# First two layers of an eight-layer kernel by halves of the tokens and without barriers, the first attention begun inside the layer before it, and the latent stage in another order

## What was changed

- Layers 0 and 1 work by halves of 4 tiles, and the two drains with barriers between the three stages are gone; engines wait for the parts of the weights by semaphore instead. The clearing of VM on GpSimd stands ahead of the first norm, and the tanh of the gates ahead of the first copy on ScalarE.
- In layer 1 the moments of q are taken from PSUM, with the bias added to the mean. Scaling and squares of q go in four pieces, the last square on VectorE. The scores and the eight largest of tile 0 come before the reciprocal norms. The gelu is done after tile 0's exponentials. GpSimd forms the pair weights of tile t-1 ahead of the product of tile t.
- While layer 1 ends, VectorE takes the moments for layer 2's norm, ScalarE normalises tiles 0 to 3, TensorE projects the keys of tiles 0 and 1 and turns tiles 0 to 3. Tiles 4 to 7 follow inside the attention's steps 2 and 3, as does the product for the experts' output bias, which stood at the start of the third stage.
- In the latent stage the norm of half 1 is turned before the output product of half 0, and the two idle products between are gone; `up3` and `down3` of half 0 are put in smaller portions between the steps of half 1's attention; the last idle products are two instead of four, and half 0's last addition to x comes after that of half 1's attention.

```diff
-        LAYERS = (0, 1, 2)
+        LAYERS = (0,)
...
+        def half_rstd_pool(g, n, j):
+            half = slice(4 * j, 4 * j + 4)
+            g.wait_ge(var_ready, 2 * n + j + 1)
+            g.tensor_scalar(shifted[:, half], MV[:, half, 1], EPS, None, ALU.add).then_inc(own_pool, 1)
+            g.wait_ge(own_pool, 2 * n + j + 2)
+            g.tensor_tensor(rstd[:, half], shifted[:, half], minus_half[:, 0:4], ALU.pow).then_inc(std_ready, 1)
...
+        def half_moments_vector(v, o, j):
+            for t in range(4 * j, 4 * j + 4):
+                o.mark(v.bn_stats(STATS[:, t, :], x_tile(t)))
+            o.settle()
+            for t in range(4 * j, 4 * j + 4):
+                ins = v.bn_aggr(MV[:, t, :], STATS[:, t, :])
+            ins.then_inc(var_ready, 1)
+
+        def half_scaled_vector(v, n, j):
+            v.wait_ge(std_ready, 2 * n + j + 1)
+            for t in range(4 * j, 4 * j + 4):
+                v.tensor_scalar(h_tile(t), x_tile(t), MV[:, t, 0:1], rstd[:, t:t + 1], ALU.subtract, ALU.mult)\
+                    .then_inc(normed, 1)
+
...
         def l0x_vector(v, o):
             v.wait_ge(in_x, 16)
-            norm_vector(v, o, x_tile, h_tile, 0, meanwhile=lambda: context_mean_vector(v, o))
+            for j in range(2):
+                half_moments_vector(v, o, j)
+            context_mean_vector(v, o)
+            for j in range(2):
+                half_scaled_vector(v, 0, j)
             v.wait_ge(gate_ready, 1)
             for j in range(2):
                 v.wait_ge(l0_out, j + 1)
-                add_to_x(v, 0, j, bank[2 + j][:, :])
+                o.link(add_to_x(v, 0, j, bank[2 + j][:, :]))
+                half_moments_vector(v, o, j)
+                if j == 0:
+                    v.wait_ge(in_pack[1], 16)
+                    v.tensor_tensor(keysq, W("pk_keys"), W("pk_keys"), ALU.mult).then_inc(pk_keys, 1)
 
...
+            for j in range(2):
+                context_rows_tensor(pe, j)
+                half_turn_tensor(pe, 0, j)
+                if j == 1:
+                    l0x_half_tensor(pe, 0)
...
         def l0f_vector(v, o):
-            norm_vector(v, o, x_tile, h_tile, 1, meanwhile=lambda: l0f_ahead_vector(v, o))
+            for j in range(2):
+                half_scaled_vector(v, 1, j)
             l0f_keys_vector(v, o)
+            l0f_ahead_vector(v, o)
+            l0f_spread_keys_vector(v, o)
 
             st = pkst[:, 0:24].rearrange("p (a c) -> p a c", a=4)
             agg = pkst[:, 24:28].rearrange("p (a c) -> p a c", a=2)
-            for a_ in range(2):
-                for j in range(2):
-                    v.wait_ge(pk_qa, 2 * a_ + j + 1)
-                    o.mark(v.bn_stats(st[:, 2 * a_ + j, :], qa[:, a_, HALF * j:HALF * j + HALF]))
-            o.settle()
+            for j in range(2):
+                for a_ in range(2):
+                    v.wait_ge(pk_q, 2 * j + a_ + 1)
+                    v.bn_stats(st[:, 2 * a_ + j, :], bank[4 + 2 * a_ + j][:, :]).then_inc(pk_moments, 1)
+            v.wait_ge(pk_moments, 4)
             for a_ in range(2):
                 o.mark(v.bn_aggr(agg[:, a_, :], st[:, 2 * a_:2 * a_ + 2, :].rearrange("p a c -> p (a c)")))
             o.settle()
+            o.link(v.tensor_tensor(agg[:, :, 0], agg[:, :, 0], W("pk_bq"), ALU.add))
             msq = pkst[:, 28:30]
             o.link(v.tensor_tensor(msq, agg[:, :, 0], agg[:, :, 0], ALU.mult))
             v.tensor_tensor(agg[:, :, 1], agg[:, :, 1], msq, ALU.add).then_inc(pk_rowstat, 1)
...
             o.link(v.tensor_tensor(shift, W("pk_beta"), pkst[:, 38:39], ALU.subtract))
-            for a_ in range(2):
-                v.tensor_scalar(qn[:, a_, :], qa[:, a_, :], scale, shift, ALU.mult, ALU.add).then_inc(pk_qn, 1)
-            l0f_spread_keys_vector(v, o)
+            for j in range(2):
+                here = slice(HALF * j, HALF * j + HALF)
+                for a_ in range(2):
+                    v.wait_ge(pk_qa, 2 * j + a_ + 1)
+                    v.tensor_scalar(qn[:, a_, here], qa[:, a_, here], scale, shift, ALU.mult, ALU.add)\
+                        .then_inc(pk_qn, 1)
+            v.wait_ge(pk_qn, 4)
+            v.tensor_tensor(sq[:, 1, HALF:2 * HALF], qn[:, 1, HALF:2 * HALF], qn[:, 1, HALF:2 * HALF], ALU.mult)\
+                .then_inc(pk_last_sq, 1)
 
             v.wait_ge(pk_norm2, 1)
-            v.tensor_scalar(n2, bank[3][:, :], 1e-24, None, ALU.max).then_inc(pk_n2, 1)
+            for j in range(2):
+                here = slice(HALF // 2 * j, HALF // 2 * (j + 1))
+                v.tensor_scalar(n2[:, here], bank[3][:, here], 1e-24, None, ALU.max).then_inc(pk_n2, 1)
+            largest_vector(v, o, 0)
             v.wait_ge(pk_rn, 2)
             o.link(v.reciprocal(rn, rn))
             v.tensor_copy(rn_p, rn).then_inc(pk_rn, 1)
@@ -402,9 +429,8 @@
                     raw0, raw1 = (raw.rearrange("p (h c) k -> p h c k", c=2)[:, :, c] for c in range(2))
                     top = top8[t % 2].rearrange("p (g k) -> p g k", g=PK_GROUPS)
                     fourth = top.rearrange("p (h c) k -> p h c k", c=2)[:, :, :, PK_TOP - 1:PK_TOP]
...
+                if step == TILES:
+                    next_stats_vector(v, o, 0, range(4))
+                elif step == TILES + 1:
+                    next_shift_vector(v, 0)
+                    next_stats_vector(v, o, 1, (4, 5))
+                elif step == TILES + 2:
+                    next_stats_vector(v, o, 1, (6,))
+                elif step == TILES + 3:
+                    next_stats_vector(v, o, 1, (7,))
...
+        def next_shift_vector(v, j):
+            half = slice(4 * j, 4 * j + 4)
+            v.wait_ge(std_ready, 4 + j + 1)
+            v.scalar_tensor_tensor(nshift[:, half], MV[:, half, 0], -1.0, rstd[:, half], ALU.mult, ALU.mult)\
+                .then_inc(c1_shift, 1)
+
+        def next_normalise_scalar(a, j):
+            a.wait_ge(c1_shift, j + 1)
+            for t in range(4 * j, 4 * j + 4):
+                a.activation(h_tile(t), x_tile(t), ACT.Identity, bias=nshift[:, t:t + 1], scale=rstd[:, t:t + 1])\
+                    .then_inc(normed, 1)
+
+        def next_turn_tensor(pe, j):
+            for t in range(4 * j, 4 * j + 4):
+                pe.wait_ge(normed, 2 * TILES + t + 1)
+                ins = pe.transpose(bank[4][:, P * (t % 4):P * (t % 4) + P], h_tile(t), ident)
+            ins.then_inc(turned, 1)
+
+        def next_turn_scalar(a, j):
+            a.wait_ge(turned, 4 + j + 1)
+            a.copy(HT[:, HALF * j:HALF * j + HALF], bank[4][:, :]).then_inc(ht_ready, 1)
+
+        def keys_ahead_tensor(pe):
+            pe.wait_ge(in_pack[2], REST)
+            pe.wait_ge(pk_mask, TILES)
+            pe.wait_ge(pk_chosen, TILES)
+            for i in range(AHEAD):
+                pe.matmul(bank[5 + i][:, 0:P], W("a1_k"), CT[:, P * i:P * i + P], start=True, stop=True)\
+                    .then_inc(a_keys, 1)
+
+        def keys_ahead_scalar(a):
+            for i in range(AHEAD):
+                a.wait_ge(a_keys, i + 1)
+                a.copy(KT[:, P * i:P * i + P], bank[5 + i][:, 0:P]).then_inc(a_k, 1)
...
-            for t in range(3):
+            scores(0)
+            for c in range(4):
+                pe.wait_ge(pk_n2, c // 2 + 1)
+                ins = pe.transpose(bank[2][:, P * c:P * c + P], n2[:, P * c:P * c + P], ident)
+            ins.then_inc(pk_n2t, 1)
+            for t in (1, 2):
                 scores(t)
...
+                if t == TILES - 2:
+                    keys_ahead_tensor(pe)
...
                     up(t - 1)
+            next_turn_tensor(pe, 0)
             up(TILES - 1)
...
-            for j in range(2):
-                a.wait_ge(pk_eh, j + 1)
-                a.activation(gelu_t[:, HALF * j:HALF * j + HALF], bank[j][:, :], ACT.Gelu).then_inc(pk_gelu, 1)
             a.wait_ge(pk_qvar, 1)
             a.activation(pkst[:, 35:36], pkst[:, 34:35], ACT.Sqrt).then_inc(pk_qrstd, 1)
-            for a_ in range(2):
-                a.wait_ge(pk_qn, a_ + 1)
-                a.activation(sq[:, a_, :], qn[:, a_, :], ACT.Square).then_inc(pk_sq, 1)
+            for i in range(3):
+                j, a_ = divmod(i, 2)
+                a.wait_ge(pk_qn, i + 1)
+                a.activation(sq[:, a_, HALF * j:HALF * j + HALF], qn[:, a_, HALF * j:HALF * j + HALF], ACT.Square)\
+                    .then_inc(pk_sq, 1)
+            position_bias_scalar(a, range(2))
             a.wait_ge(pk_n2t, 1)
             for j in range(2):
...
-                position_bias_scalar(a, range(2 * t, 2 * t + 2))
+                if t == 0:
+                    for j in range(2):
+                        a.wait_ge(pk_eh, j + 1)
+                        a.activation(gelu_t[:, HALF * j:HALF * j + HALF], bank[j][:, :], ACT.Gelu).then_inc(pk_gelu, 1)
+                else:
+                    position_bias_scalar(a, range(2 * t, 2 * t + 2))
...
         def l0f_pool(g):
             for step in range(TILES + 1):
-                t = step
```

(164 more changed lines are left out.)

89 lines of the change are left out of this document (33 added, 56 removed).

## What the kernel has to compute

```python
# layer 0: concat(norm(x), mean of the context) times W, plus b
x = x + tanh(g_xattn[0]) * (concat(layernorm(x), mean(ctx, tokens)) @ W.T + b)
# layer 1: product keys. The moments of q run over ALL tokens
q = layernorm(x) @ Wq + bq;  q = (q - mean(q)) / sqrt(var(q) + eps) * gamma + beta
s0, s1 = l2norm(q0) @ l2norm(k0).T, l2norm(q1) @ l2norm(k1).T   # 8 heads, 32 keys each
w = softmax(top4(s0) + top4(s1))                                # 16 pairs of 128 experts
x = x + tanh(g_ffn[0]) * sum(w * gelu(layernorm(x) @ down[idx]) * up[idx])
# layer 2: attention to the context, 16 heads of 8, position bias, 1 added to the softmax's sum
# layers 3, 4, 5: experts of attention, attention with rotary positions, 16 gated experts
# layer 6: attention of layernorm(x) (latents) over context and latents, 2 heads of 64
# layer 7: x + tanh(g_ffn[3]) * (relu(layernorm(x) @ weff) ** 2 @ peff)
```

## Where the time went without the edit

| | before |
|---|---|
| time, median of 3 runs | 506.18 us (504.37 to 506.93) |
| profiled execution: its time, its span | 504.67 us, 502.9 us |
| mean granted TensorE clock | 0.929 of full speed |
| TensorE matmul busy | 412.5 us (82%) |
| VectorE busy | 366.8 us (73%) |
| ScalarE busy | 217.2 us (43%) |
| GpSimd busy | 178.2 us (35%) |

### One profiled run, no edit

The page is one execution under the profiler, slowest core; times in us unless marked ns, Lnnn a source line. Parts: engine busy times, 40 slices in busy tenths (PEclk is TensorE's granted clock), DMA queues, the critical chain, the costliest instruction groups (busy, mean ns, idle before and its releaser), DMA issues. The chain is left out here.

```text
span 502.9 us, 11112 instructions
## 1 busy us (share of the span) xinstructions
PE 412.5 (82%) x4322; PEld 275.9 (55%) x4322; DVE 366.8 (73%) x1107; ACT 217.2 (43%) x483; POOL 178.2 (35%) x181
## 2 busy tenths in 40 slices
PE   3575597779979778979999877879879999987986
PEld 1433575446656435757666665546545556664654
DVE  5656895369985579778888699779977868666443
ACT  0173862245544256445564343155535324534512
POOL 4200645334311426935957755656011100001010
PEclk9876799779988899989999799989999999988899
DMA  8800000000000000000000000000100000000000
GB/s 326 366 0 0 3 0 2 1 1 1 4 1 1 1 1 1 3 1 4 1 3 3 1 2 4 0 1 11 36 1 0 2 0 1 1 2 0 1 21 22
DMA packets 5064, 10.45 MB, mean 21 GB/s; under 512 B 530, under 2 KB 3730, under 8 KB 4628
## 3 DMA queue, kind: packets, MB, share of 16 engines
q1 hardware_dynamic: 5012, 9.74, 5.1%
HBM read 9.21 MB, written 0.52 MB: 19 GB/s over the span
## 5 line engine op out<-in xcount | busy, mean ns | idle before, releaser
L1169 PE MATMUL bank<-HT,pack 128*128 128x256 f32 x128 | 41.1, 434 | 10.3 <-ACT KBD L1182 8.2
L1218 POOL TENSOR_TENSOR scratch<-scratch,probs 128x512 f32<-128x512 f32 x28 | 35.3, 1270 | 15.8 <-ACT scratch L1191 15.8
L1169 PEld LDWEIGHTS bank<-HT,pack 128*128 128x128 f32 x128 | 21.7, 203 | 20.0 <-ACT KBD L1182 13.2
L778 ACT ACTIVATE probs<-probs 128x512 f32<-128x512 f32 x32 | 20.2, 631 | 25.8 <-DVE probs L814 25.8
L1288 DVE TENSOR_TENSOR probsT<-bank,probs 128x512 f32<-128x512 f32 x32 | 20.5, 682 | 11.1 <-PE bank L1385 11.1
L1649 POOL TENSOR_SCALAR var_eps<-mean_var 128x4 f32<-128x4 f32 x6 | 1.4, 228 | 72.4 <-DVE mean_var L1639 72.4
L535 PE MATMUL bank<-pack,scratch 128*128 128x128 f32 x128 | 19.6, 301 | 8.3 <-POOL scratch L598 8.3
L1452 POOL TENSOR_TENSOR KT<-KT,KBD 128x512 f32<-128x512 f32 x16 | 16.7, 1043 | 27.0 <-DVE KBD L1277 26.7
L1261 DVE TENSOR_REDUCE rowmax<-bank 128x8 f32<-128x512 f32 x32 | 21.8, 680 | 6.0 <-PE bank L1339 5.8
L1428 ACT COPY probsT<-bank 128x512 f32<-128x512 f32 x32 | 18.7, 585 | 14.4 <-PE bank L1365 14.3
L810 DVE TENSOR_REDUCE rowmax<-bank 128x8 f32<-128x512 f32 x32 | 22.0, 687 | 3.4 <-PE bank L650 2.9
(11 more groups left out here) (363 smaller groups left out, 1108.1 us busy)
## 6 DMA issues: line engine op xcount, KB each, us to landing
pack<-in_pack SPq DMA_DIRECT2D x1, 2048.0 KB, 10.6
pack<-in_pack SPq DMA_DIRECT2D x1, 1736.0 KB, 15.1
pack<-in_pack SPq DMA_DIRECT2D x1, 1163.5 KB, 17.4
pack<-in_pack SPq DMA_DIRECT2D x1, 576.5 KB, 5.0
X<-in_x SPq DMA_DIRECT2D x1, 512.0 KB, 4.1
ctxT<-in_ctxt SPq DMA_DIRECT2D x1, 512.0 KB
pack<-in_pack SPq DMA_DIRECT2D x1, 512.0 KB, 11.4
QT<-in_ctx SPq DMA_DIRECT2D x1, 512.0 KB
```

The costliest lines, as they stand in the source:

```text
L778: a.activation(PB[:, at:at + HALF], PB[:, at:at + HALF], ACT.Exp).then_inc(a_exp, 1)
L1169: ins = pe.matmul(out[:, 0:2 * P], W("e_k" if kind == "K" else "e_q", P * i, P), HT[:, 2 * P * q:2 * P * q + 2 * P], start=True, stop=True)
L1218: g.tensor_tensor(qx[:, q % 2, i].rearrange("p b (s k) -> p b s k", s=2), qs[q_count(n) % 2].rearrange("p (b k) -> p b k", b=4)[:, :, None ...
```

## Forecast, written ahead of the run

The prediction took the kernel to be bound, where the change acts, by chains across engines, not by one engine. Three stretches of 8, 9 and 6 us sum to 23: 506 minus 23 is 483 us, range 474 to 493.

## Timing with the edit

The kernel now needs 4.6% less time.

The changed kernel takes 482.39 us (median of 4 runs, 481.46 to 483.50) against 505.38 us for the kernel before on the same chip (4 runs, 504.37 to 506.93). The ratio is 0.9543, with a 95% interval of 0.9508 to 0.9579: 23.0 us less. The forecast was 483 us, 474 to 493.

A forecast was written before the change was run, and what follows sets the result against it.

The forecast's parts named there:

- First stretch: Before the product-key tiles start: waits removed ahead of that loop, less about 2 us for the gelu, sum 8 us gained.
- The moved clearing of VM: Layer 0's first normalisation: without the clearing beside it, 2.14 us instead of 3.93, so 1.8 us gained.
- Working by halves: Layers 0 and 1 ahead of the product-key loop: halves let additions, moments and turns overlap, estimated 3.5 us gained.
- Moments from PSUM, pieces of squares and gelu off the chain: Layer 1 ahead of the product-key loop: these three together give some 3 us more.
- Maxima behind the norms: Start of the product-key loop: the first maxima, 1.67 us, hide behind the norms.
- The gelu between tiles 0 and 1: In the product-key loop: the gelu with its tables costs about 2 us.
- Second stretch: Between the last product-key tile and first attention: first scores 11 us earlier, some 2 us taken back, sum 9 us gained.
- The two us of giving back: First attention steps: the second half's norm and the bias product, now placed there, take some 2 us back.
- Third stretch: Latent stage: some 4 us around half 1's projection plus perhaps 2 us net from up3, sum 6 us gained.
- Half 1's projection: Latent stage: idle products hold TensorE 3.62 us and the projection starts late though its norm was ready; some 4 us gained.
- Splitting up3: Latent stage: half 1's scores waited 4.02 us for all of up3; three quarters moves behind them, perhaps 2 us net gained.
- The way to the other side: Latent stage and first attention: lower TensorE clock, plus table loads and inserted work, give all back, 509 us; slower, chance 0.02.

## Looking back

### Why the prediction was right in its sum and wrong in its terms

**The main cause.** The kernel became 23.0 us faster because three chains across engines lost their waits; the engines' work hardly changed (VectorE 366.8 and 365.2 us busy). 9.5 of the 23 us come from the latent stage: with its old order put back the kernel took 491.84 us instead of 482.39, and its new order alone took 8.7 us off the kernel before. The largest single piece of the rest that a run isolates is the norm of layer 2 done while layer 1's last tiles drain: with that norm after the last addition the kernel took 489.63 us. The gain before the product-key loop is read from traces alone. The forecast of 483 us held by luck: the first stretch was priced 3.4 us too high and the third 3.6 us too low.

**First stretch, forecast 8 us, measured 4.6.** This is from the start to the last addition of layer 1; two more traces with the same instructions up to there (the idle products or the whole latent order put back) give 6.0 and 4.1. The maxima of tile 0 begin at 40.16 us instead of 46.21, but the first selection that uses them only at 43.05 instead of 47.91, and the loop is 0.23 us longer. Step by step:

- The moved clearing of VM was given 1.8 us, and rightly: TensorE had waited 1.78 us for the slowed normalisation (3.93 us against 2.14). With the clearing alone put back it hit another operation, the spreading of the context mean, and TensorE began its products 1.8 us later.
- Working by halves was given 3.5 us. This is the term that was mis-sized. From the first addition to layer 1's first query product it is 8.13 us instead of 9.78, 1.65 us, the same in all six traces of the changed front. Ahead of the first addition nothing certain was added: that addition came 1.2 us earlier in this trace, less than the clearing alone gives, and 0.9 to 2.5 us earlier, counted from the first moments, in five traces of the changed front. Together clearing and halves gave 2.9 us here (the query products start at 24.68 us instead of 27.55), and 2.6 to 4.1 in the five. TensorE has the context's products (2.08 and 1.91 us) between the two turns and is busy without a gap from 10.04 us to the first addition, so the overlap had little to win there.
- Moments from PSUM, pieces of squares and gelu off the chain were given 3 us. They gave 0.8: from the first query product to the clamped norms it is 14.13 us (24.68 to 38.81) instead of 14.92. Leaving a ScalarE copy out of the chain did not bring the moments forward, because VectorE now does the position and key work (25.06 to 28.30) in front of them; that work lay inside the norm's wait before.
- Maxima behind the norms were given 1.67 us, and gave 1.2: the selection follows the clamped norms after 4.24 us instead of 5.44. The reciprocal now waits for the maxima, since ScalarE had the norms at 40.94 us and VectorE took them at 41.74.
- The gelu between tiles 0 and 1 was given a cost of 2 us. The loop took 40.17 us instead of 39.94, with the moments for the next norm inside it: 0.2 us. The position bias of that tile had been moved ahead of the loop on ScalarE; how much slack that left was not measured.

**Second stretch, forecast 9 us, measured 9.0.** 11 us were forecast up to the first scores and 2 given back. It was 9.46 from the last addition to the first scores, and 0.45 given back up to half 0's last expert addition 344 us later. The forecast said that the first scores would come 2 to 3 us after the last addition; they came 5.1 us after it. The missing 2 to 3 us are a cost that the forecast left out: a VectorE operation of 128x4 elements took 1.86 us, because GpSimd had begun a 1.9 us operation 0.06 us earlier, TensorE waited, and then its clock fell to a mean of 0.55 for the 5.1 us that followed. With one wait added, so that GpSimd came second, the operation took 0.16 us, the clock stayed full, the scores came 3.1 us after the last addition, and the kernel took 478.31 us (ratio 0.9457 against 0.9543). The two us of giving back, for the second half's norm and the bias product, did not come as a price of that work: from the first scores to the attention's first addition to x it is 22.03 us instead of 21.91, with 22 more TensorE records in it, so the work fitted into waits within VectorE's pace. But the 0.45 us of this trace is the smallest of its kind. The stretch from the first scores to half 0's last expert addition took 343.4 and 343.3 us in two traces with the old front, and 343.8 to 348.6 us in six with the new one, the longer the lower the granted clock in parts of it: the last two tiles of this attention took 12.37 us at 0.86 in some and 14.79 at 0.66 in others, and the next layer up to its first addition 52.0 us at 0.97 in some and 54.2 at 0.87 in others. Whether the new front causes this, and so gives back its two us after all, no run shows.

**Third stretch, forecast 6 us, measured 9.6.** The mechanisms were right, and a term was left out. Half 1's projection was given 4 us and gave 4.9 (11.67 us from half 0's last expert addition to it, now 6.75). With the idle products alone put back in front of the turn the kernel took 484.23 us and that distance was 8.73, so only 2.0 of the 4.9 are theirs; the other 2.9 (1.6 by another trace of the old order) come from turning half 1 before half 0's output product, which itself waits for a copy on ScalarE. Splitting up3 was given 2 us and gave 2.5 (projection to scores 15.33 us, now 12.88). The term left out stands at the end of half 1's attention: before, two portions of half 0's down3 (1.16 and 1.06 us of TensorE) and the output bias's row (1.12 us) stood ahead of its turn; now one portion does, the second runs while the output product waits for ScalarE's copy, and the row is done earlier. From the first reciprocal to half 1's addition it is 3.96 us instead of 5.91, 2.0 us. Two of the last four idle products and the later addition of half 0 brought nothing that shows: from half 1's addition to the end it is 16.57 us instead of 16.63.

**The way to the other side.** A lower clock without the idle products, giving everything back: the mean granted clock of the last stretch was 0.93 after and 0.91 before, so nothing of the sort in the latent stage. Locally it is visible: behind the idle products the turn and the output product took 1.06 and 1.12 us, without them 1.23 and 1.82. That is 0.8 us against the 2.8 us by which the products put the turn off. Ahead of the first attention the stretch up to the first scores ran at a mean clock of 0.55; before the change that stretch had 0.72, and 0.50 in its last 7.4 us, so this was not new.

### What to carry to other kernels

Price an overlap by what the next engine in the chain does in that time: here halves won 1.65 us of a hoped-for 3.5, because TensorE was busy without a gap for most of it, while a wait of 1.8 us that TensorE really had was worth its full length to the products behind it, and products moved into another wait paid 2.0 us although nothing was removed. Work of the next layer can be begun in the drain of the last one, but look at each small operation on that new path for an engine that starts something long just before it: one wait of 1.7 us cost 3.7 us at its place, since TensorE's clock fell behind it. Work that was put into a pipeline whose pace another engine sets cost almost nothing there, both for the gelu and for the second half's norm. And compare a stretch over several traces before a small difference in it is put down to the change: the first addition to x moved by 1.6 us between executions of the same instructions.

### What the hardware showed

- VectorE and GpSimd held each other up in two pairs of operations. A scalar_tensor_tensor of 128x4 with both inputs in on-chip memory took 1.86 us beside a GpSimd tensor_tensor (about 1.9 us each) that began 0.06 us earlier, and 0.15 to 0.16 us otherwise. A tensor_scalar of 128x1024 took 2.83 us beside a GpSimd memset of 2.23 us, and 0.69 us otherwise. The Trainium skill, page "SBUF — State Buffer", section "SBUF: two separate sides", describes a port pair shared by the two engines as an exclusive lock: "the other fully blocks". By that rule the loser ends just after the winner; the traces agree, since the 1.86 us end at 80.88, where the first GpSimd operation of 1.9 us ends too. In the second case the profile starts the VectorE record 0.06 us before GpSimd's, so the order of the starts in a profile does not tell who held the pair.
- TensorE's granted clock fell from 1.00 to a mean of 0.55 after a stretch in which it was busy 3.16 of 4.20 us, and stayed at 1.00 where it was busy for all 2.50 us. The same 29 matmuls took 5.09 and 3.11 us. The Trainium skill, page "TensorE: Matmul & The Clock Gate", section "What's actually happening", says that the gate follows how busy the engine has been; the traces agree at this place, and in four traces with the gap against one without it.
- The same instructions take different times between executions, with the granted clock: half 0's last expert addition came 343.8 us after the first scores in the changed kernel, 346.8 us (88.43 to 435.23) in the one with the latent order put back and 348.4 us in the one with the idle products put back. The layer behind this attention, up to its first addition, took 52.0, 52.3 and 54.2 us of that, at mean clocks of 0.97, 0.97 and 0.87. Differences of 2 to 5 us between single traces over so long a stretch say nothing; a distance within a stage that repeats over traces does.
